# Attention on one core: exponentials written to the PSUM banks of scores already read, and the weighing passes of PE set between the score passes

## Chip, cores and metric

One NeuronCore of a Trainium2 chip. The metric is the time of one launch on the device, in microseconds (us), the median of several runs. Engines: PE multiplies matrices (PEld is its loading of weights), DVE is the vector engine, ACT the scalar engine, POOL is GpSimd, SP issues most of the DMAs.

## What is computed

One block of a "metaformer" on x, 512 channels by 4096 tokens (64 x 64). The channels of each token are normalised, self-attention with relative position bias is added, and then a mixture of eight 512 x 512 matrices, the matrix chosen by the value of the token's first normalised channel:

```python
q, k, v = map(to_heads, split(w_qkv @ ln_c(x)))       # 4 heads of 128
q = q * SCALE
sim = einsum('bhid,bhjd->bhij', q, k) + rel_pos_bias(q, rel_height, rel_width)
out = softmax(sim, axis=-1) @ v
x = x + out
t = x as tokens; t = t + ffn(ln_t(t))                 # one of 8 matrices per token
```

The bias of query i and key j is the sum of one term that depends on the key's column and one that depends on its row.

## The kernel before

Three stages follow each other: `project` (normalise, make q, k, v and the two bias tables), `attend`, and `bin_experts` (the eight matrices). The change is in `attend` (L527 to L889) and in three rings of buffers that `metaformer_block` makes for it (L1302 to L1306).

Products of fp32 accuracy are made of fp16 halves: a number is kept as high half and low half, and `split_product` (L63) issues three matmuls, low x high (L66), high x low (L67), high x high (L68), into one PSUM bank.

`attend` works on 64 blocks (4 heads x 16), each of 256 queries against all 4096 keys. A block has 8 steps; step s = (t, c) takes 128 queries (t = 0, 1) against 1024 keys (c = 0 to 3). Two blocks are a group (512 tokens): q, the bias rows, x and the stored output come by groups, k and v by heads. For one step, in order:

1. POOL (`position`, L700) adds the column term and the row term into `pos`, 128 x 1024, from SBUF to SBUF.
2. PE (`score`, L726) makes the scores of 128 x 1024, in a buffer of two PSUM banks: six matmuls of 512 columns.
3. DVE (`bias`, L821) adds `pos` to the scores, writes `rows[s]` in SBUF, and takes each row's maximum. After steps 3 and 7, L829 and L831 make the maximum over all keys.
4. ACT (`exponent`, L785) takes the exponential of `rows[s]` in place, with the rows' sums, and (`high`, L794) copies it to fp16, the high half of `r_both[c]`.
5. DVE (`low`, L837) subtracts: row times a constant less the high half is the low half of `r_both[c]`.
6. SP (`turn`, L646) issues a DMA transposition of both halves into `p_both`.
7. PE (`weigh`, L743) multiplies with v: 12 matmuls of 256 columns a step, all 96 of a block summed in one PSUM bank. The first weighing of a block needs the transpositions of its steps 0 and 4, the third those of 1 and 5, and so on (L749).

At the end of a block ACT copies the sum out (`copy_out`, L800), PE transposes it (`turn_out`, L763), DVE divides, adds x (L857) and takes statistics (L866), POOL keeps the first column (L710).

Each engine runs its own list, written out by hand as a software pipeline: at step s of block n it does the work of EXP_LAG (4, ACT), LOW_LAG (5, DVE) or WEIGH_LAG (12, PE) steps earlier, found by `behind` (L597). In a step PE does score, then at TURN_STEP the transpositions of the output, then weigh; DVE does low, then bias, then the small operations of a block (steps 5 and 6); ACT does copy_out at step 4, then exponent and high. Engines wait for each other by semaphores: a score waits until the biasing two steps earlier has read its buffer (L734, `SCORES = 2`), `high` until the transposition of four steps earlier has landed (L793), a block's first weighing until ACT has copied the output of two blocks earlier (L746; `o_ps` has two banks, used in turn). SP's list (L669 to L689) has a transposition a step, and in each second block of a group: after step 2 the store of the group before and the load of x, after step 3 four DMAs of bias, after step 4 the load of q. Of the eight PSUM banks scores have four, `o_ps` two, `turn_ps` one.

The lists are a loop of four blocks (L604), after four blocks written out for the start.

## Time and profile before

| | |
|---|---|
| median of 3 runs | 2211.29 us (2209.09 to 2212.02) |
| profiled execution, its own time | 2205.89 us |
| its span | 2203.7 us |
| busy: PE, DVE, POOL, ACT | 1911.7, 1802.3, 1509.5, 1376.5 us |
| granted TensorE clock, mean | 0.964 |
| `attend`, first to last biasing | 367.8 to 1974.5 us |

The span runs from the first to the last instruction of the profiled execution; the execution's own time is 2.2 us more. Busy times overlap, so they don't add up to the span. DVE's and POOL's are durations from the start of an instruction to its end, with anything that holds it up while it runs; a PE matmul's duration is longer than the distance to the next one. In timeline rows the columns are start, duration, engine, line, operation, output<-inputs, and count; a bracket is the idle time before it and what ended that. In rows of busy times they are the stretch, its length, the busy us of PE, PEld, DVE, ACT and POOL (each with its count of instructions), the granted TensorE clock, the DMA share and GB/s.

### The profile page before, as it was taken

The numbers are of one execution on the slowest core, as the hardware profiler recorded it, in microseconds if no ns is written. First come the engines' busy times: TensorE is split into PE (matmuls) and PEld (weight loads), VectorE is DVE, ScalarE is ACT, GpSimd is POOL, SyncE is SP. The second block draws the span as 40 slices with busy tenths as digits, with TensorE's granted clock in tenths as the row PEclk, the third lists the DMA queues.
The fourth block names the chain that finished last, engine by engine and source line by source line (L and its number), as shares of the span: only waits on it lengthen the run. The fifth ranks groups of instructions, "written<-read, shape, count | busy, mean of one in ns | idle before, by whom it ended". The sixth has DMA issues, their size and how long they took to land. (4 is left out here: it accounts for less than half of the span.)

```text
span 2203.7 us, 37360 instructions
## 1 busy us (share of the span) xinstructions
PE 1911.7 (87%) x11684; PEld 1292.2 (59%) x11685; DVE 1802.3 (82%) x2737; ACT 1376.5 (62%) x1827; POOL 1509.5 (68%) x675
## 2 busy tenths in 40 slices
PE   5999998888989888989997898989789988983797
PEld 4777775555555555555654565556455555552676
DVE  5434434999999988999998899999889999996664
ACT  3333333877878667877776687868667787883111
POOL 1000003988989777988996798989778998973454
PEclk9999998999999999999999999999999999995899
DMA  4445447999999999999999999999999999997343
GB/s 150 146 152 165 139 140 204 184 188 184 199 185 197 200 209 181 203 185 192 198 197 208 196 198 184 196 181 206 197 209 185 198 191 188 197 197 199 101 143 100
DMA packets 1221292, 400.65 MB, mean 182 GB/s; under 512 B 1110142, under 2 KB 1200766, under 8 KB 1221248
## 3 DMA queue, kind: packets, MB, share of 16 engines
q1 hardware_dynamic: 1214848, 381.21, 83.9%
q0 software_dynamic: 6400, 18.92, 2.6%
q8 instruction: 19, 0.31, 0.1%
q14 instruction: 25, 0.20, 0.0%
HBM read 72.84 MB, written 60.85 MB: 61 GB/s over the span
## 5 line engine op out<-in xcount | busy, mean ns | idle before, releaser
L700 POOL TENSOR_TENSOR a_pos<-bias_by_column,bias_by_row 128x1024 f32<-128x1024 f32 x512 | 1344.7, 2654 | 539.9 <-SPq L619 334.6
L837 DVE SCALAR_TENSOR_TENSOR a_r<-a_rows,a_r 128x1024 f16<-128x1024 f32 x512 | 845.3, 1651 | 48.1 <-ACT a_r L794 43.2
L785 ACT ACTIVATE a_rows<-a_rows,a_neg_top,scales 128x1024 f32<-128x1024 f32 x512 | 629.6, 1230 | 282.4 <-DVE a_neg_top L831 282.2
L821 DVE CUSTOM_DVE_ANT_0 a_rows<-a_score,a_pos 128x1024 f32<-128x1024 f32 x512 | 620.5, 1212 | 46.0 <-PE a_score L68 33.5
L66 PE MATMUL a_o<-a_p,a_v 128*128 128x256 f16 x2048 | 568.3, 277 | 98.9 <-DMA a_p<-a_r 98.0
L794 ACT ACTIVATE a_r<-a_rows 128x1024 f16<-128x1024 f32 x512 | 541.2, 1057 | 121.6 <-DMA a_p<-a_r 99.5
L68 PE MATMUL a_o<-a_p,a_v 128*128 128x256 f16 x2048 | 568.7, 278 | 0.0
L67 PE MATMUL a_o<-a_p,a_v 128*128 128x256 f16 x2048 | 568.3, 277 | 0.0
L66 PE MATMUL a_score<-k,q 128*128 128x512 f16 x1024 | 400.4, 391 | 106.8 <-DVE a_tops L821 76.8
L67 PE MATMUL a_score<-k,q 128*128 128x512 f16 x1024 | 397.1, 388 | 0.0
L68 PE MATMUL a_score<-k,q 128*128 128x512 f16 x1024 | 395.0, 386 | 0.0
L66 PEld LDWEIGHTS a_o<-a_p,a_v 128*128 128x128 f16 x2048 | 203.1, 99 | 188.1 <-DMA a_p<-a_r 109.0
L67 PEld LDWEIGHTS a_o<-a_p,a_v 128*128 128x128 f16 x2048 | 203.7, 99 | 67.6 <-issue 0.7
L66 PEld LDWEIGHTS a_score<-k,q 128*128 128x128 f16 x1024 | 101.7, 99 | 237.3 <-DVE a_tops L821 135.1
L435 DVE SCALAR_TENSOR_TENSOR p_out<-p_bank,scales,p_out 128x512 f16<-128x512 f32 x96 | 72.0, 750 | 194.8 <-ACT p_out L358 194.8
L68 PEld LDWEIGHTS a_o<-a_p,a_v 128*128 128x128 f16 x2048 | 204.0, 100 | 26.7
L358 ACT ACTIVATE p_out<-p_bank,scales 128x512 f16<-128x512 f32 x96 | 66.0, 687 | 188.0 <-PE p_bank L68 188.0
L68 PEld LDWEIGHTS a_score<-k,q 128*128 128x128 f16 x1024 | 102.2, 100 | 127.4 <-issue 11.0
L67 PEld LDWEIGHTS a_score<-k,q 128*128 128x128 f16 x1024 | 102.4, 100 | 67.7 <-issue 5.3
L66 PE MATMUL p_bank<-p_xhi,p_w_lo 128*128 128x512 f32 x256 | 105.1, 411 | 0.0
L68 PE MATMUL p_bank<-p_xhi,p_w_hi 128*128 128x512 f32 x256 | 101.9, 398 | 0.0
L67 PE MATMUL p_bank<-p_xlo,p_w_hi 128*128 128x512 f32 x256 | 101.8, 398 | 0.0
(144 smaller groups left out, 1744.0 us busy)
## 6 DMA issues: line engine op xcount, KB each, us to landing
rel_products<-p_rel SPq DMA_DIRECT2D x32, 512.0 KB, 3.1
p_x<-x_t SPq DMA_DIRECT2D x8, 1024.0 KB, 6.2
q_halves<-p_out SPq DMA_DIRECT2D x32, 256.0 KB, 2.6
k_halves<-p_out SPq DMA_DIRECT2D x32, 256.0 KB, 2.6
v_halves<-p_out SPq DMA_DIRECT2D x32, 256.0 KB, 2.3
q<-q_halves SPq DMA_DIRECT2D x32, 256.0 KB, 3.7
k<-k_halves SPq DMA_DIRECT2D x16, 512.0 KB, 4.8
a_v<-v_halves SPq DMA_DIRECT2D x16, 512.0 KB, 5.1
```

Source lines behind the costliest of these rows:

```text
L66: pe.matmul(out, w_lo, m_hi, start=first, stop=False)
L67: pe.matmul(out, w_hi, m_lo, start=False, stop=False)
L68: return pe.matmul(out, w_hi, m_hi, start=False, stop=last)
L358: act.activation(half_of(idx, 0), whole_of(idx), ACT.Copy, scale=scale_of(idx)).then_inc(hi_done, 1)
L435: dve.scalar_tensor_tensor(out=half_of(idx, 1), in0=whole_of(idx), scalar=scale_of(idx), in1=half_of(idx, 0), op0=ALU.mult, op1=ALU.subtra ...
L700: pool.tensor_tensor(pos[c][:, :].rearrange("p (x y) -> p x y", y=SIDE), lw[own][:, k, :].unsqueeze(1).to_broadcast([P, CH // SIDE, SIDE]) ...
L785: act.activation(row, row, ACT.Exp, bias=neg_top[:, t:t + 1], scale=scales[:, TRUE_LOGITS:TRUE_LOGITS + 1], accum_out=sums[like % 2][:, t, ...
L794: act.activation(r_both[c][:, 0, :], rows[s][:, :], ACT.Copy, scale=2.0 ** P_UP).then_inc(hi_done, 1)
L821: dve.tensor_tensor_reduce(rows[s][:, :], score_of(s)[:, :], pos[c][:, :], 1.0, -3.0e38, ALU.add, ALU.max, tops[:, t, c:c + 1]) \
L837: dve.scalar_tensor_tensor(out=r_both[c][:, 1, :], in0=rows[s][:, :], scalar=2.0 ** P_UP, in1=r_both[c][:, 0, :], op0=ALU.mult, op1=ALU.su ...
```

## The change

The exponential no longer goes back to `rows[s]` in SBUF. Three PSUM buffers of two banks each (`pair_ps`) serve in turn for scores and for exponentials: the exponentials of step g go to the buffer of the scores of step g + 4, once these have been biased. `high` and `low` read them there. Scores of step g may be written when the lower half of step g - 7 is done. `o_ps` has one bank instead of two, so a block's first weighing waits for the copy of the block just before. On PE the 6 score passes and 12 weighing passes of a step are issued as one score pass, two weighing passes, and so on; the waits of the weighing come behind the first score pass. All lags are one step longer. q and the bias rows have rings of three buffers instead of two, the waits ahead of their loads ask for the group before, and the loop has six blocks instead of four, so that every index of a ring is a constant in it. The arithmetic is the same.

```diff
@@ -528,14 +529,17 @@
            lw, lh, k_loaded, q_loaded, bias_loaded):
     NBLK = HEADS * NBQ
     GROUPS = HEADS * NB
+    LAP = 3 * B // QB
     STEPS = TPQ * CPT
     JPC = CH // P
     PER_GROUP = B // QB
     BEHIND = CPT
-    SCORES = 2
-    EXP_LAG, LOW_LAG, WEIGH_LAG = 4, 5, 12
+    PEELED = 4
+    PAIRS = 3
+    PASSES = 3
+    EXP_LAG, LOW_LAG, WEIGH_LAG = 5, 6, 13
     TILES_PER_STEP = JT // STEPS
-    COPY_STEP, TURN_STEP, ADD_STEP, SEE_STEP, SUM_STEP = 4, 5, 5, 6, 6
+    COPY_STEP, TURN_STEP, ADD_STEP, SEE_STEP, SUM_STEP = 5, 6, 6, 7, 6
...
-        score_ps = [ctx.enter_context(nc.psum_tensor(f"a_score{i}", [P, CH], F32)) for i in range(SCORES)]
-        o_ps = [ctx.enter_context(nc.psum_tensor(f"a_o{i}", [P, B], F32)) for i in range(2)]
+        pair_ps = [ctx.enter_context(nc.psum_tensor(f"a_pair{i}", [P, CH], F32)) for i in range(PAIRS)]
+        o_ps = ctx.enter_context(nc.psum_tensor("a_o", [P, B], F32))
...
-        def score_of(s):
-            return score_ps[s % SCORES]
+        def score_of(like, s):
+            return pair_ps[(like * STEPS + s) % PAIRS]
+
+        def weights_of(like, s):
+
+            return pair_ps[(like * STEPS + s + CPT) % PAIRS]
...
+
+            for n in range(PEELED):
+                one(n, n, n // LAP)
+            with eng.Fori(0, (NBLK - PEELED) // LAP) as m:
+                for i in range(LAP):
+                    one(m * LAP + PEELED + i, PEELED + i, m + (PEELED + i) // LAP)
+            one(NBLK, NBLK, NBLK // LAP)
+            one(NBLK + 1, NBLK + 1, NBLK // LAP)
...
                         if s == 3 and last and group + 2 < GROUPS:
-                            sp.wait_ge(biased, (n + 1) * STEPS + BEHIND)
+                            sp.wait_ge(biased, group * PER_GROUP * STEPS + BEHIND)
                             load_bias(group + 2)
                         if s == 4 and last and group + 2 < GROUPS:
-                            sp.wait_ge(scored, (n + 1) * STEPS)
-                            load_q(sp, q_dram, q_sb[group % 2], group + 2, q_loaded[group % 2])
+                            sp.wait_ge(scored, group * PER_GROUP * STEPS)
+                            ring = (group + 2) % RINGS
+                            load_q(sp, q_dram, q_sb[ring], group + 2, q_loaded[ring])
...
@@ -723,36 +733,44 @@
             @block.tensor
             def _(pe):
-                def score(n, like, s):
+                def wait_score(n, like, lap, s):
                     t, c = divmod(s, CPT)
                     g = n * STEPS + s
                     group = like // PER_GROUP
                     if s == 0 and like % PER_GROUP == 0:
-                        pe.wait_ge(q_loaded[group % 2], 16 * (n // (2 * PER_GROUP) + 1))
+                        pe.wait_ge(q_loaded[group % RINGS], 16 * (lap + 1))
                     if t == 0:
                         pe.wait_ge(k_loaded[c], 16 * (n // NBQ + 1))
-                    pe.wait_ge(biased, g + 1 - SCORES + BEHIND)
+                    if like * STEPS + s >= PAIRS + CPT:
+                        pe.wait_ge(lo_done, g + 1 - PAIRS - CPT)
+                    elif like * STEPS + s >= PAIRS:
+                        pe.wait_ge(biased, g + 1 - PAIRS + BEHIND)
+
+                def score_pass(like, s, i):
+                    t, c = divmod(s, CPT)
+                    half, i = divmod(i, PASSES)
+                    w, m = [(1, 0), (0, 1), (0, 0)][i]
+                    ring = like // PER_GROUP % RINGS
                     q = slice(tile_of(like, t) * P, (tile_of(like, t) + 1) * P)
-                    for half in range(CH // B):
-                        k = slice(c * CH + half * B, c * CH + (half + 1) * B)
-                        out = score_of(s)[:, half * B:(half + 1) * B]
-                        mm = split_product(pe, out, q_sb[group % 2][:, 0, q], q_sb[group % 2][:, 1, q],
-                                           k_sb[:, 0, k], k_sb[:, 1, k], True, True)
-                    mm.then_inc(scored, 1)
-
-                def weigh(n, like, s):
+                    k = slice(c * CH + half * B, c * CH + (half + 1) * B)
+                    return pe.matmul(score_of(like, s)[:, half * B:(half + 1) * B], q_sb[ring][:, w, q], k_sb[:, m, k],
+                                     start=i == 0, stop=i == PASSES - 1)
+
+                def wait_weigh(n, like, s):
                     c = s // 2
-                    if s == 0 and like >= 2:
-                        pe.wait_ge(o_copied, n - 1)
+                    if s == 0 and like >= 1:
+                        pe.wait_ge(o_copied, n)
                     if s % 2 == 0:
                         pe.wait_ge(v_loaded[c], 16 * (n // NBQ + 1))
                         pe.wait_ge(turned[c], 16 * TPQ * (n + 1))
-                    for i in range(TILES_PER_STEP):
-                        j = s * TILES_PER_STEP + i
-                        mm = split_product(pe, o_ps[like % 2][:, 0:QB], v_half(j, 0), v_half(j, 1),
-                                           p_both[like % 2][c][:, j % JPC, :], p_both[like % 2][c][:, JPC + j % JPC, :],
-                                           j == 0, j == JT - 1)
-                    mm.then_inc(weighed, 1)
+
+                def weigh_pass(like, s, i):
+                    c = s // 2
+                    j, i = divmod(i, PASSES)
+                    j += s * TILES_PER_STEP
+                    w, m = [(1, 0), (0, 1), (0, 0)][i]
+                    return pe.matmul(o_ps[:, 0:QB], v_half(j, w), p_both[like % 2][c][:, m * JPC + j % JPC, :],
+                                     start=j == 0 and i == 0, stop=j == JT - 1 and i == PASSES - 1)
                 def turn_out(n, like):
...
@@ -763,15 +781,26 @@
                         mm = pe.transpose(turn_ps[:, own], o_t[:, own], ident[:, :])
                     mm.then_inc(o_turned, 1)
-                def one(n, like):
+                def one(n, like, lap):
+                    scores, weighs = CH // B * PASSES, TILES_PER_STEP * PASSES
                     for s in range(STEPS):
+                        late = behind(n, like, s, WEIGH_LAG)
                         if like < NBLK:
-                            score(n, like, s)
+                            wait_score(n, like, lap, s)
+                        for i in range(scores):
+                            if like < NBLK:
+                                mm = score_pass(like, s, i)
+                                if i == scores - 1:
+                                    mm.then_inc(scored, 1)
+                            if late:
+                                if i == 0:
+                                    wait_weigh(*late)
+                                for k in range(i * weighs // scores, (i + 1) * weighs // scores):
+                                    mm = weigh_pass(late[1], late[2], k)
+                                if i == scores - 1:
+                                    mm.then_inc(weighed, 1)
                         if s == TURN_STEP and like >= 2:
                             turn_out(n - 2, like - 2)
-                        late = behind(n, like, s, WEIGH_LAG)
-                        if late:
-                            weigh(*late)
                 all_blocks(pe, one)
...
@@ -781,8 +810,11 @@
                     t, c = divmod(s, CPT)
                     if c == 0:
                         act.wait_ge(neg_done, n * TPQ + t + 1)
-                    row = rows[s][:, :]
-                    act.activation(row, row, ACT.Exp, bias=neg_top[:, t:t + 1],
+                    if like * STEPS + s + CPT < NBLK * STEPS:
+                        act.wait_ge(biased, n * STEPS + s + CPT + 1 + BEHIND)
+                    else:
+                        act.wait_ge(lo_done, n * STEPS + s + CPT - PAIRS - CPT + 1)
+                    act.activation(weights_of(like, s)[:, :], rows[s][:, :], ACT.Exp, bias=neg_top[:, t:t + 1],
                                    scale=scales[:, TRUE_LOGITS:TRUE_LOGITS + 1],
                                    accum_out=sums[like % 2][:, t, c:c + 1]).then_inc(exp_done, 1)
...
@@ -791,16 +823,16 @@
                     act.wait_ge(exp_done, n * STEPS + s + 1)
                     if t or like:
                         act.wait_ge(turned[c], 16 * (n * TPQ + t))
-                    act.activation(r_both[c][:, 0, :], rows[s][:, :], ACT.Copy, scale=2.0 ** P_UP).then_inc(hi_done, 1)
+                    act.activation(r_both[c][:, 0, :], weights_of(like, s)[:, :], ACT.Copy, scale=2.0 ** P_UP).then_inc(hi_done, 1)
                 def copy_out(n, like):
                     act.wait_ge(weighed, (n + 1) * STEPS)
                     if like >= 1:
                         act.wait_ge(o_turned, n)
-                    act.activation(o_t[:, :], o_ps[like % 2][:, 0:QB], ACT.Copy,
+                    act.activation(o_t[:, :], o_ps[:, 0:QB], ACT.Copy,
                                    scale=scales[:, TRUE_VALUES:TRUE_VALUES + 1]).then_inc(o_copied, 1)
-                def one(n, like):
+                def one(n, like, lap):
                     for s in range(STEPS):
                         if s == COPY_STEP and like >= 2:
                             copy_out(n - 2, like - 2)
...
@@ -819,7 +851,7 @@
                     dve.wait_ge(scored, n * STEPS + s + 1)
                     own_wait(dve, passed)
                     dve.tensor_tensor_reduce(
-                        rows[s][:, :], score_of(s)[:, :], pos[c][:, :],
+                        rows[s][:, :], score_of(like, s)[:, :], pos[c][:, :],
                         1.0, -3.0e38, ALU.add, ALU.max, tops[:, t, c:c + 1]) \
                        .then_inc(biased, 1)
...
@@ -834,7 +866,7 @@
                 def low(n, like, s):
                     c = s % CPT
                     dve.wait_ge(hi_done, n * STEPS + s + 1)
-                    dve.scalar_tensor_tensor(out=r_both[c][:, 1, :], in0=rows[s][:, :], scalar=2.0 ** P_UP, in1=r_both[c][:, 0, :],
+                    dve.scalar_tensor_tensor(out=r_both[c][:, 1, :], in0=weights_of(like, s)[:, :], scalar=2.0 ** P_UP, in1=r_both[c][:, 0, :],
                                              op0=ALU.mult, op1=ALU.subtract).then_inc(lo_done, 1)
                 def denominators(n, like):
...
-            q_sb = [pre.enter_context(nc.sbuf_tensor(f"q{i}", [P, 2, B], F16)) for i in range(2)]
+            q_sb = [pre.enter_context(nc.sbuf_tensor(f"q{i}", [P, 2, B], F16)) for i in range(RINGS)]
...
```

## Rows read from the trace of the kernel before

**Rows 1.** Busy times by stage: two stretches of 16 steps, one behind the other.

```profile
971.25:1016.95 45.70, 41.91 (x283) 27.35 (x284) 44.84 (x69) 36.40 (x48) 43.81 (x17) 1.00 1.04 199
1016.95:1069.72 52.77, 46.75 (x304) 29.19 (x301) 50.43 (x69) 39.54 (x54) 44.87 (x20) 0.97 0.97 188
```

**Rows 2.** Single lines: duration in ns as min/median/max, first and last start.

```profile
L837 DVE SCALAR_TENSOR_TENSOR a_r<-a_rows,a_r x512: 1203/1529/2944, 377.5 to 1985.6; 128x1024 f16<-128x1024 f32 x171
...
L821 DVE CUSTOM_DVE_ANT_0 a_rows<-a_score,a_pos x512: 1208/1211/1226, 367.8 to 1974.5; 128x1024 f32<-128x1024 f32 x171
...
L700 POOL TENSOR_TENSOR a_pos<-bias_by_column,bias_by_row x512: 1892/2880/2963, 364.8 to 1964.9; 128x1024 f32<-128x1024 f32 x171
```

**Rows 3.** Timelines of POOL and DVE, in either rhythm.

```profile
995.93 20.01 POOL L700 TENSOR_TENSOR a_pos<-bias_by_column,bias_by_row 128x1024 f32<-128x1024 f32 x7
...
1036.88 1.21 DVE L821 CUSTOM_DVE_ANT_0 a_rows<-a_score,a_pos 128x1024 f32<-128x1024 f32 x1
...
1038.02 0.47 DVE L866 BATCH_NORM_STATS2 h_stats<-a_o_out 128x128 f32 x2
...
1038.28 1.90 POOL L700 TENSOR_TENSOR a_pos<-bias_by_column,bias_by_row 128x1024 f32<-128x1024 f32 x1 [2.40 <-DVE a_tops L821]
...
1038.67 2.58 DVE L837 SCALAR_TENSOR_TENSOR a_r<-a_rows,a_r 128x1024 f16<-128x1024 f32 x1
```

**Rows 4.** The page's costliest groups: busy us, mean ns, idle before and its releaser.

```profile
L700 POOL TENSOR_TENSOR a_pos<-bias_by_column,bias_by_row 128x1024 f32<-128x1024 f32 x512 | 1344.7, 2654 | 539.9 <-SPq L619 334.6
L837 DVE SCALAR_TENSOR_TENSOR a_r<-a_rows,a_r 128x1024 f16<-128x1024 f32 x512 | 845.3, 1651 | 48.1 <-ACT a_r L794 43.2 <-issue 4.3
...
L794 ACT ACTIVATE a_r<-a_rows 128x1024 f16<-128x1024 f32 x512 | 541.2, 1057 | 121.6 <-DMA a_p<-a_r 99.5
```

**Rows 5.** Timeline of SP: transpositions of steps 2 and 4, and six in a row.

```profile
1014.27 1.75 SPq L646 DMA_TRANSPOSE a_p<-a_r  x1
...
1023.90 1.48 SPq L646 DMA_TRANSPOSE a_p<-a_r  x1
...
1085.96 15.04 SPq L646 DMA_TRANSPOSE a_p<-a_r  x6
```

**Rows 6.** Timeline of PE at a late transposition, and busy times just behind it.

```profile
1028.30 0.28 PE L66 MATMUL a_o<-a_p,a_v 128*128 128x256 f16 x1 [2.77 <-DMA a_p<-a_r]
...
1029.60:1033.00 3.40, 3.40 (x12) 1.62 (x11) 2.06 (x4) 2.99 (x5) 3.40 (x2) 0.50 0.98 199
```

**Rows 7.** Lines of the first stage that read PSUM, from DVE and from ACT.

```profile
L435 DVE SCALAR_TENSOR_TENSOR p_out<-p_bank,scales,p_out x96: 719/750/753, 37.1 to 360.8; 128x512 f16<-128x512 f32 x96
...
L364 ACT ACTIVATE p_rel<-p_relps,scales x32: 1113/1117/1120, 40.6 to 340.5; 128x1024 f32<-128x1024 f32 x32
```

**Rows 8.** Timeline of ACT: an exponential, and the output copy behind its `high`.

```profile
1022.85 1.23 ACT L785 ACTIVATE a_rows<-a_rows,a_neg_top,scales 128x1024 f32<-128x1024 f32 x1
...
1025.16 0.46 ACT L800 ACTIVATE a_o_t<-a_o,scales 128x256 f32<-128x256 f32 x1
```

**Rows 9.** Timeline of PE: the first passes of weigh, score and turn_out, and the biasing.

```profile
1002.75 0.28 PE L66 MATMUL a_o<-a_p,a_v 128*128 128x256 f16 x1
...
1004.07 0.38 PE L66 MATMUL a_score<-k,q 128*128 128x512 f16 x1
...
1005.36 0.38 PE L763 MATMUL a_turn<-identity,a_o_t 128*128 128x128 f32 x2
...
1005.50 1.21 DVE L821 CUSTOM_DVE_ANT_0 a_rows<-a_score,a_pos 128x1024 f32<-128x1024 f32 x1
```

**Rows 10.** Timeline of DVE: a biasing and the lower half behind it, twice.

```profile
1002.66 1.21 DVE L821 CUSTOM_DVE_ANT_0 a_rows<-a_score,a_pos 128x1024 f32<-128x1024 f32 x1
...
1004.24 1.34 DVE L837 SCALAR_TENSOR_TENSOR a_r<-a_rows,a_r 128x1024 f16<-128x1024 f32 x1
...
1032.56 1.23 DVE L821 CUSTOM_DVE_ANT_0 a_rows<-a_score,a_pos 128x1024 f32<-128x1024 f32 x1 [1.18 <-PE a_score L68]
...
1034.23 2.72 DVE L837 SCALAR_TENSOR_TENSOR a_r<-a_rows,a_r 128x1024 f16<-128x1024 f32 x1
```

More of the change, by code:

```diff
@@ L20 @@
 NBQ = T // QB
+RINGS = 3
 JT = T // P
@@ L604, in all_blocks @@
         def all_blocks(eng, one):
-            for n in range(4):
-                one(n, n)
-            with eng.Fori(1, NBLK // 4) as m:
-                for i in range(4):
-                    one(m * 4 + i, 4 + i)
-            one(NBLK, NBLK)
-            one(NBLK + 1, NBLK + 1)
+            for n in range(PEELED):
[5 more added lines that the diff above has]
+            one(NBLK + 1, NBLK + 1, NBLK // LAP)
         with nc.Block() as block:
@@ L629, in load_bias @@
                 def load_bias(group):
-                    load_bias_group(sp, rel_dram, lw[group % 2], lh[group % 2], group, bias_loaded[group % 2])
+                    load_bias_group(sp, rel_dram, lw[group % RINGS], lh[group % RINGS], group, bias_loaded[group % RINGS])
                 def load_x(group):
@@ L695, in position @@
                     t, c = divmod(s, CPT)
-                    own, k = like // PER_GROUP % 2, tile_of(like, t)
+                    own, k = like // PER_GROUP % RINGS, tile_of(like, t)
                     pool.wait_ge(biased, n * STEPS + s + 1)
@@ L799, in copy_out, with one @@
                         act.wait_ge(o_turned, n)
-                    act.activation(o_t[:, :], o_ps[like % 2][:, 0:QB], ACT.Copy,
+                    act.activation(o_t[:, :], o_ps[:, 0:QB], ACT.Copy,
                                    scale=scales[:, TRUE_VALUES:TRUE_VALUES + 1]).then_inc(o_copied, 1)
-                def one(n, like):
+                def one(n, like, lap):
                     for s in range(STEPS):
@@ L867, in statistics, with one @@
                                      o_out[:, tile_of(like, t), :]).then_inc(seen, 1)
-                def one(n, like):
+                def one(n, like, lap):
                     for s in range(STEPS):
```

10 lines of the change are left out of this document (5 added, 5 removed).

## The prediction

> **What bounds the kernel now.** I read the stages first. The attention in the middle of the kernel has 512 steps (64 blocks of 8), and four compute engines share them. In 45.70 us for 16 steps (one group of 512 tokens) PE is busy 41.9, DVE 44.8, ACT 36.4, POOL 43.8, and the DMA share is 1.04 [rows 1]: nothing idle enough to be left out. The next 16 steps take 52.77 with nearly the same busy times. Together 98.47, so a group is 49.2, and 32 x 49.2 = 1575 of the 1606.7 between the first and the last of the 512 biasings (367.8 to 1974.5) [rows 1, 2].
>
> Then the lines. The lower half (L837) takes 1203 ns at best and 2944 at worst, POOL's sum of positions (L700) 1892 to 2963, while the biasing (L821) keeps to 1208 to 1226 [rows 2]. L837 and L700 read two SBUF operands each; L821 reads one, and one from PSUM. In order of time the reader is to see two rhythms: seven sums of POOL without a pause, 20.01 us or 2.86 each; later one that starts first and takes its bare 1.90 (1038.28), and then L837 takes 2.58 (1038.67) [rows 3]. They exclude each other: 845.3 - 512 x 1.203 = 229 us on DVE, 1344.7 - 512 x 1.9 = 372 us on POOL [rows 4].
>
> What tips the order is a late transposition. In every second block SP has six other issues between the transpositions of steps 2 and 4 (a store, a load, four of bias) and that of step 3: 1014.27 to 1023.90, 9.63 us [rows 5]. PE needs step 4 for a block's first weighing and resumes at 1028.30 after 2.77 us of idling; soon the granted clock is 0.50 for 3.4 us (1.2 GHz, not 2.4) [rows 6].
>
> **The change, part by part.**
> *Lower half from PSUM.* It keeps one SBUF input, like L821, so I take the exclusion as gone. Its duration: not below the best SBUF case, 1.20; above, L435 needs 750 ns for 512 columns from PSUM, and 512 more at L821's 1211/1024 make 1.36 [rows 2, 7]. I take 1.24, near L821. POOL comes to 1.9 x 8, some 16 us a block: off the path.
> *ACT.* The exponential writes PSUM, which no row has; the copy reads PSUM: L364 does that in 1.117 against 1.057 from SBUF in L794 [rows 4, 7]. 0.06 either way for each; I keep 2.31 from an exponential's start to what follows its copy (1022.85 to 1025.16) [rows 8]. The Trainium skill (ScalarE: Activation LUTs, "Step-by-step: what each stage is for") calls PSUM the lower-latency destination for ScalarE; no row here shows it, and it would only shorten the copy's wait below.
> *PE.* The passes stay. Twelve weighing passes take 1.32 (1002.75 to 1004.07), six score passes 1.29 (to 1005.36), so a step is 2.61; the two output transpositions add 0.2 a block [rows 9]. What moves is what waits for what. A score pass now waits for the lower half of seven steps back, which DVE runs just ahead of the last biasing before it; it used to wait for the biasing two steps back. With two weighing passes behind each score pass the last one begins 5 x (0.215 + 0.22) = 2.18 after the first instead of 1.08. And the wait for the weights stands behind the first score pass: five of six, and DVE behind them, are queued after it. All six stood ahead of it.
> *One output bank, not two.* A block's first weighing waits until ACT has copied the last block's output (L800), and ACT does that behind an exponential and its copy.
> *Rings of three for q and bias.* The issues keep their places on SP, behind the transpositions of steps 3 and 4; only their waits are met earlier, and what hides that is the transposition ahead of them. Nothing. *Loop of six blocks, not four:* five turns fewer; L837 idles 4.3 us for "issue" in all [rows 4]. Nothing. *Lags one longer:* a step more to fill, +3.
>
> **The sum for a block.** S(s) is PE's start of step s, and S(3) = 0. DVE's chain: the biasing starts 0.35 after the last score pass (5 x 0.215 after 1004.07, then 1005.50) [rows 9], at S + 2.52; 1.14 to DVE's next instruction; 1.24 for the lower half; 0.05 to PE. So S(s+2) >= S(s) + 4.95 + x, with x what DVE does in between: maxima 0.44 (1.58 from 1002.66 to 1004.24, less 1.14), output 0.53 (1032.56 to 1034.23, less 1.14), statistics and sums 0.65 (1038.02 to 1038.67) [rows 3, 10]. In their new steps: 0.44 after 3, some 0.77 after 6, some 0.84 after 7. PE's own: S(s+1) >= S(s) + 2.61.
> S(4) = 2.61, S(5) = 5.39 by the chain (5.22 by PE). Step 5 has the first weighing. Its copy: the biasing of step 3 ends at 2.52 + 1.22 = 3.74, then 0.05 + 2.31, L800's 0.46, 0.05: 6.61, where PE asks at 5.39 + 0.22. **Wait 1.0.** S(6) = 9.00, S(7) = 11.83, and on: S(0) = 14.72, S(1) = 17.62, S(2) = 20.23, S(3) = 22.84. A block is 22.8, and 21.8 without that wait.
> In every second block the same weighing also waits for step 4's transposition. The lower half of step 2 ends 4.95 before S(3); SP issues at -4.87, step 4 follows 9.63 later at 4.76, and PE resumed 4.40 after such an issue [rows 5, 6]: 9.16, where PE asks at 5.61. **Wait 3.55**, with the copy's inside it. It is longer than the 2.77 after which the clock fell, so I let it fall: 3.4 us at half speed, PE without slack, 1.7. Block: 21.8 + 3.55 + 1.7 = 27.1.
> A group is 49.9 against 49.2: +22, filling +3. The boundaries between heads cost 1607 - 1575 = 32 now; the k and v loads keep their places, so that stays. Profiled time 2205.9 + 25 = 2231; the median of the runs is 5.4 above the profiled one: **2236**. The port gives back its time, and two waits on PE, one new and one that now reaches DVE, take it.
>
> **Rivals.**
> (a) *The clock stays up*, the waits as summed. For: the wait may be shorter than I have it. Against: 2.77 was enough to see it fall. Group 48.2: -32 + 3, **2182**.
> (b) *DMA becomes the bound* and covers both waits, DVE and ACT running further ahead than I let them. Six transpositions back to back took 15.04, 2.51 each; the other issues cost 9.63 - 2 x 2.51 = 4.6 [rows 5]. Group 16 x 2.51 + 4.6 = 44.8, with one more load 45.3: -125 + 3, **2089**. Against: in this order on PE scores stand behind the wait.
> (c) *The exclusion stays*, since L837 still reads one SBUF operand and writes one: the change doesn't do what it seems to. At its mean of 1.65 the chain is 5.36 + x, a block 0.6 to 1.5 more, +38 to +96 on my sum: about **2300**. Against: the flat L821, with POOL busy beside it. The Trainium skill (SBUF — State Buffer, "Who interferes with whom") has only instructions with two SBUF inputs contend with a reading GpSimd; rows 2 agree, and by that rule (c) is out.
> The forecast is the slower one of the four with (c); (a) and (b) are faster. It decides at a block's first weighing: waits of 1.0 and 3.5, with the clock, are slower than now; the group breaks even at 0.7 us less.
>
> **How the numbers follow.** Forecast 0.50, (a) 0.20, (b) 0.14, (c) 0.10, sums in between 0.06. Every 0.05 by which a step is mis-sized moves the total by 26, so the forecast alone spans 2200 to 2275. Within 0.2% (4.4 us, about what a measurement of this kernel can tell from no change) 0.07; faster 0.36: (a), (b) and the forecast's lower tail; slower 0.57. The range, 2165 to 2290, takes in (a) and the near part of (c); (b) and a tail are left out.
>
> **What would show it.** Right: L837 flat and below 1.36, L700 at 1.9, POOL's busy time near 1140; at the first weighing 64 waits, near 1.0 on L800 and near 3.5 on the DMA, a granted clock of 0.50 behind the long ones; DVE idle ahead of L821 for PE. Wrong: L837 still spread (c); no wait of PE for the transposition over 1 us (b); a clock of 1.00 through the groups (a); exponentials far from 1.23, or a PE step other than 2.6.

## The result, and the profile after

| | before | after |
|---|---|---|
| median of 4 runs, us | 2210.19 (2204.81 to 2212.02) | 2296.39 (2292.0 to 2297.49) |
| profiled span, us | 2203.7 | 2293.5 |
| first to last of the 512 biasings, us | 1606.7 | 1693.2 (367.3 to 2060.5) |
| mean granted clock | 0.964 | 0.951 |

The ratio is 1.0382 (1.0355 to 1.0409): slower by 86 us, where I had said 26. All of it lies in the attention.

From the page of the changed kernel (line, operation, count | busy us, mean ns | idle before it and its releaser). L710 was L700, L817 the exponential, L853 was L821, L869 was L837, L826 was L794:

```profile
PE 1939.8 (85%) x11684; PEld 1305.1 (57%) x11685; DVE 1601.9 (70%) x2737; ACT 1397.3 (61%) x1827; POOL 1091.3 (48%) x675
...
L710 POOL TENSOR_TENSOR a_pos<-bias_by_column,bias_by_row 128x1024 f32<-128x1024 f32 x512 | 972.8, 1901 | 1040.7 <-DVE a_tops L853 705.6
...
L817 ACT ACTIVATE a_pair<-a_rows,a_neg_top,scales 128x1024 f32<-128x1024 f32 x512 | 618.7, 1208 | 411.3 <-DVE a_tops L853 411.2
L853 DVE CUSTOM_DVE_ANT_0 a_rows<-a_pair,a_pos 128x1024 f32<-128x1024 f32 x512 | 625.1, 1221 | 329.7 <-issue 300.6
L869 DVE SCALAR_TENSOR_TENSOR a_r<-a_pair,a_r 128x1024 f16<-128x1024 f32 x512 | 622.5, 1216 | 53.1 <-issue 43.5
L826 ACT ACTIVATE a_r<-a_pair 128x1024 f16<-128x1024 f32 x512 | 524.4, 1024 | 60.2 <-DMA a_p<-a_r 36.0
```

The port did what was forecast: the lower half is flat at 1216 ns (it had a mean of 1.65 us), POOL's sum takes its bare 1901 [rows 4]. DVE has 223 us less to do in that line, POOL 372. Now they idle. Who waits for whom in the attention (waiting engine and line <- releaser: us, times, longest):

```profile
POOL a_pos L710 <- DVE a_tops L853: 705.6, 499, 10.5
ACT a_pair L817 <- DVE a_tops L853: 411.2, 442, 6.2
DVE a_rows L853 <- issue: 299.1, 257, 7.7
PEld a_pair L756 <- DVE a_r L869: 139.9, 175, 4.7
...
PE a_o L772 <- DMA a_p<-a_r: 110.7, 34, 9.2
...
DVE a_r L869 <- issue: 43.5, 9, 5.3
...
PE a_o L772 <- ACT a_o_t L832: 26.4, 29, 1.1
```

DVE's 299 us of "issue" ahead of the biasing have no releaser in the profile, but in the timelines PE's scores are late each time (one is shown below). The 34 waits for the transposition are half of the blocks, as forecast, and the 29 for the output copy are the other half. The 43.5 us in 9 waits ahead of L869 were 4.3 in all [rows 4]: they are new, and they were not in my sum.

The time by stage, one round of the loop of six blocks (busy us of each engine, granted clock, DMA share, GB/s):

```profile
615.66:665.62 49.96, 45.09 (x292) 28.73 (x292) 41.24 (x69) 37.93 (x50) 30.58 (x18) 0.97 0.99 187
665.62:717.17 51.55, 45.16 (x292) 28.74 (x292) 41.30 (x69) 38.35 (x51) 30.66 (x19) 0.97 1.04 184
717.17:773.75 56.58, 46.54 (x292) 29.26 (x292) 41.34 (x70) 38.80 (x51) 30.77 (x19) 0.94 1.03 187
```

Three groups take 158.1, or 52.7 each, against 49.2 [rows 1]. Block by block, from one block's first biasing to the next, the typical round is 26.4, 23.6, 28.0, 23.6, 27.9, 28.6, with the jump back at its end. The second group, of 51.6, is what the forecast was about (49.9); at the end of the third stands the jump back (28.6 in place of 23.6; the block behind it is 1.6 shorter).

PE at the first weighing of a block, where only the copy is late (start, us, operation, [idle before <- releaser]):

```profile
705.79 0.39 PE L772 MATMUL a_o<-a_p,a_v 128*128 128x256 f16 x2 [0.91 <-ACT a_o_t L832]
```

and at that of the next block, where the transposition is:

```profile
728.12 0.39 PE L756 MATMUL a_pair<-k,q 128*128 128x512 f16 x1 [0.21 <-DVE a_r L869]
732.33 0.61 PE L772 MATMUL a_o<-a_p,a_v 128*128 128x256 f16 x2 [3.82 <-DMA a_p<-a_r]
732.73 0.63 PE L756 MATMUL a_pair<-k,q 128*128 128x512 f16 x1
```

0.91 and 3.82, where I had 1.0 and 3.55. Matmuls of 0.63 instead of 0.38 behind the long wait are the clock at its lower level until 734.9 (granted clock 0.50 between 732.3 and 734.9). DVE in the same stretch:

```profile
726.72 0.21 DVE L863 TENSOR_SCALAR a_neg_top<-a_top,scales 128x1 f32<-128x1 f32 x1
726.85 1.21 DVE L869 SCALAR_TENSOR_TENSOR a_r<-a_pair,a_r 128x1024 f16<-128x1024 f32 x1
727.98 1.21 DVE L853 CUSTOM_DVE_ANT_0 a_rows<-a_pair,a_pos 128x1024 f32<-128x1024 f32 x1
729.12 0.08 DVE L853 DVE_READ_ACCUMULATOR2_ANT a_tops<- 128x1 f32 x1
729.12 1.22 DVE L869 SCALAR_TENSOR_TENSOR a_r<-a_pair,a_r 128x1024 f16<-128x1024 f32 x1
736.20 1.23 DVE L853 CUSTOM_DVE_ANT_0 a_rows<-a_pair,a_pos 128x1024 f32<-128x1024 f32 x1 [5.87 <-issue]
```

The biasing is held for 5.87 us by five score passes that stand behind PE's wait for weights. In a block of 23.6, DVE after steps 6 and 7, where it has no pause:

```profile
659.35 1.22 DVE L853 CUSTOM_DVE_ANT_0 a_rows<-a_pair,a_pos 128x1024 f32<-128x1024 f32 x1 [0.23 <-issue]
...
660.50 0.61 DVE L889 SCALAR_TENSOR_TENSOR a_o_out<-a_turn,a_inv,a_x_own 128x128 f32<-128x128 f32 x2
...
661.29 1.20 DVE L869 SCALAR_TENSOR_TENSOR a_r<-a_pair,a_r 128x1024 f16<-128x1024 f32 x1
662.41 1.22 DVE L853 CUSTOM_DVE_ANT_0 a_rows<-a_pair,a_pos 128x1024 f32<-128x1024 f32 x1
...
664.50 1.21 DVE L869 SCALAR_TENSOR_TENSOR a_r<-a_pair,a_r 128x1024 f16<-128x1024 f32 x1
665.62 1.22 DVE L853 CUSTOM_DVE_ANT_0 a_rows<-a_pair,a_pos 128x1024 f32<-128x1024 f32 x1
```

From biasing to biasing that is 3.06 and 3.21. Last, DVE at the loop's jump back:

```profile
609.22 0.49 DVE L898 BATCH_NORM_STATS2 h_stats<-a_o_out 128x128 f32 x2
614.52 1.23 DVE L869 SCALAR_TENSOR_TENSOR a_r<-a_pair,a_r 128x1024 f16<-128x1024 f32 x1 [4.81 <-issue]
```

DVE's branch is recorded at 609.44 and its next instruction, whatever it is, at 614.37. PE's next score pass follows it, and starts at the lower clock:

```profile
611.62 0.38 PE L772 MATMUL a_o<-a_p,a_v 128*128 128x256 f16 x2
615.80 0.61 PE L756 MATMUL a_pair<-k,q 128*128 128x512 f16 x1 [3.80 <-DVE a_r L869]
```

The page also counts the packets that carry instructions (packets, MB, share of 16 engines); before there were 19 and 25:

```profile
q8 instruction: 103, 1.69, 0.3%
q14 instruction: 74, 0.61, 0.1%
```

### The profile page after: what moved, and what is told of

It reads as the page before. It is cut to its first block and busy times, and to the rows that moved or that the text cites. A ratio compares the mean times of both kernels' runs of the same rounds, so it can differ in the third digit from the quotient of the medians.

```text
span 2293.5 us, 37696 instructions
## 1 busy us (share of the span) xinstructions
PE 1939.8 (85%) x11684; PEld 1305.1 (57%) x11685; DVE 1601.9 (70%) x2737; ACT 1397.3 (61%) x1827; POOL 1091.3 (48%) x675
## 5 line engine op out<-in xcount | busy, mean ns | idle before, releaser
L710 POOL TENSOR_TENSOR a_pos<-bias_by_column,bias_by_row 128x1024 f32<-128x1024 f32 x512 | 972.8, 1901 | 1040.7 <-DVE a_tops L853 705.6
L772 PE MATMUL a_o<-a_p,a_v 128*128 128x256 f16 x6144 | 1200.2, 280 | 137.1 <-DMA a_p<-a_r 110.7
L756 PE MATMUL a_pair<-k,q 128*128 128x512 f16 x3072 | 1196.2, 393 | 130.6 <-DVE a_r L869 89.9
L817 ACT ACTIVATE a_pair<-a_rows,a_neg_top,scales 128x1024 f32<-128x1024 f32 x512 | 618.7, 1208 | 411.3 <-DVE a_tops L853 411.2
L853 DVE CUSTOM_DVE_ANT_0 a_rows<-a_pair,a_pos 128x1024 f32<-128x1024 f32 x512 | 625.1, 1221 | 329.7 <-issue 300.6
L869 DVE SCALAR_TENSOR_TENSOR a_r<-a_pair,a_r 128x1024 f16<-128x1024 f32 x512 | 622.5, 1216 | 53.1 <-issue 43.5
L826 ACT ACTIVATE a_r<-a_pair 128x1024 f16<-128x1024 f32 x512 | 524.4, 1024 | 60.2 <-DMA a_p<-a_r 36.0
L756 PEld LDWEIGHTS a_pair<-k,q 128*128 128x128 f16 x3072 | 308.3, 100 | 242.6 <-DVE a_r L869 139.9
L817 ACT ACTIVATION_READ_ACCUMULATOR a_pair<-a_rows,a_neg_top,scales 128x1 f32 x512 | 95.5, 186 | 0.0
L67 PE MATMUL f_bank<-f_w_hi,f_xflo 128*128 x160 | 67.8, 424 | 3.5 <-DVE f_res L1281 1.6
L69 PEld LDWEIGHTS p_bank<-p_xhi,p_w_hi 128*128 128x128 f32 x256 | 48.6, 190 | 11.9
L67 PEld LDWEIGHTS p_bank<-p_xhi,p_w_lo 128*128 128x128 f32 x256 | 48.6, 190 | 10.8 <-issue 0.2
```

What stands on the lines that cost most here:

```text
L67: pe.matmul(out, w_lo, m_hi, start=first, stop=False)
L69: return pe.matmul(out, w_hi, m_hi, start=False, stop=last)
L710: pool.tensor_tensor(pos[c][:, :].rearrange("p (x y) -> p x y", y=SIDE), lw[own][:, k, :].unsqueeze(1).to_broadcast([P, CH // SIDE, SIDE]) ...
L756: return pe.matmul(score_of(like, s)[:, half * B:(half + 1) * B], q_sb[ring][:, w, q], k_sb[:, m, k], start=i == 0, stop=i == PASSES - 1)
L772: return pe.matmul(o_ps[:, 0:QB], v_half(j, w), p_both[like % 2][c][:, m * JPC + j % JPC, :], start=j == 0 and i == 0, stop=j == JT - 1 an ...
L817: act.activation(weights_of(like, s)[:, :], rows[s][:, :], ACT.Exp, bias=neg_top[:, t:t + 1], scale=scales[:, TRUE_LOGITS:TRUE_LOGITS + 1] ...
```

## The experiments

Medians in us, ratios to the kernel before with 95% intervals. "Group" is the typical time of two blocks. First come six edits of the changed kernel.

**a_order.** The wait for weights back behind the last score pass.

```diff
-                        for i in range(scores):
-                            if like < NBLK:
-                                mm = score_pass(like, s, i)
...
-                            if late:
-                                if i == 0:
-                                    wait_weigh(*late)
...
+                        if like < NBLK:
+                            for i in range(scores):
+                                mm = score_pass(like, s, i)
+                            mm.then_inc(scored, 1)
...
+                        if late:
+                            wait_weigh(*late)
```

> The changed kernel with one part undone: on PE the six score passes of a step stand together, and the wait for the weights and the twelve weighing passes behind them. Theory (waits at the first weighing reach DVE because five score passes are queued behind them, and the last score pass is late in its step): the chain of DVE shortens from 4.95 to 3.85 us over two steps and stops binding, the copy's wait vanishes, a block nears PE's own 21.1 and a group 46 to 47 in place of 52.7: some 2140 to 2170 us. Rival (the ring of three banks, a score that waits for the lower half of seven steps back, sets the pace whatever the order on PE): within 30 us of the changed kernel's 2296. Either way the exponentials, copies and lower halves keep their durations.

Measured 2202.48, 0.9976 (0.9957 to 0.9994): 94 us less than the change whole, and the most that one of its parts gives back. But it missed the 2140 to 2170: blocks of 21.1 to 21.6 still alternate with 25 to 28, since PE goes on waiting for the transposition. It missed the rival too (within 30 us of 2296). So the order is the part whose undoing gives back most, and not the only loss.

**a_straight.** The loop over blocks written out.

```diff
-            with eng.Fori(0, (NBLK - PEELED) // LAP) as m:
-                for i in range(LAP):
-                    one(m * LAP + PEELED + i, PEELED + i, m + (PEELED + i) // LAP)
+            for n in range(PEELED, NBLK):
+                one(n, n, n // LAP)
```

> The changed kernel with the loop of six blocks written out (64 blocks in a row, no jump back). Theory (each jump back costs: DVE idles some 4.9 us and PE some 1.9 with nothing that they wait for while code is fetched): 10 rounds at 3.5 us net, 2250 to 2265 us, and the steps 47 to 0 of a round lose their 8.2 and 4.5 us. Rival (the idle time at the jump is covered, since PE would wait for the transposition there anyway): 2285 to 2300.

Measured 2254.01, 1.0215 (1.019 to 1.0239), as the theory had it. The nine jumps back of ten rounds are worth 42 us. Without them the groups are 23.6 + some 27.8 but for the heads' boundaries.

**a_nocopywait.** `copy_out` reads the identity instead of `o_ps`, and the wait on `o_copied` goes; the attention's result is left out of the output.

```diff
-                    if s == 0 and like >= 1:
-                        pe.wait_ge(o_copied, n)
...
-                    act.activation(o_t[:, :], o_ps[:, 0:QB], ACT.Copy,
+                    act.activation(o_t[:, :].rearrange("p (a b) -> p a b", a=TPQ),
+                                   ident[:, :].unsqueeze(1).to_broadcast([P, TPQ, P]), ACT.Copy,
```

> The changed kernel, but the copy of a block's output reads the identity matrix in SBUF instead of the output bank, and the first weighing no longer waits for it (the attention's result is left out). Theory (the single output bank costs a block without a late transposition some 1.2 us): those blocks go from 23.6 to 22.4, the others stay near 27.9: 2250 to 2265 us. Rival (the first weighing waits for the transpositions in every block, and the copy only seems to release it): within 8 us of 2296.

Measured 2271.97, 1.0277 (1.0242 to 1.0312): 24 less. Both ranges were missed. The 23.6 blocks became 22.5, so in the blocks where nothing longer covers it the single output bank costs 1.1, near the 1.0 of the forecast; but many of the long blocks of 27.9 grew to between 28.6 and 29.4, so 24 us is less than 32 times 1.1.

**a_sp.** The bias DMAs go behind the transposition of step 5 and the q load behind that of step 6, so that the transposition of step 4 has no more of them ahead of it.

```diff
-                        if s == 3 and last and group + 2 < GROUPS:
+                        if s == 5 and last and group + 2 < GROUPS:
...
-                        if s == 4 and last and group + 2 < GROUPS:
+                        if s == 6 and last and group + 2 < GROUPS:
```

> The changed kernel with SP's four bias DMAs moved from behind the transposition of step 3 to behind that of step 5, and q's from step 4 to step 6. Theory (the long wait of every second block is for the transposition of step 4, late because of those issues): it is issued some 6 us after that of step 2 in place of 9.6, PE stops waiting for it beyond the copy, and the clock stays up: those blocks go from 27.9 to 24 or 25: 2170 to 2205 us. Rival (the DMA engines are saturated, so the time only moves to a later weighing): 2270 to 2296.

Measured 2235.62, 1.0126 (1.0095 to 1.0157): 61 less. That lies between the two ranges. Most of the 28 blocks became 24; those that end in the jump take up to 31.8.

**a_sbuf.** The exponentials back in the SBUF rows, all else as changed.

```diff
-                    act.activation(weights_of(like, s)[:, :], rows[s][:, :], ACT.Exp, bias=neg_top[:, t:t + 1],
+                    act.activation(rows[s][:, :], rows[s][:, :], ACT.Exp, bias=neg_top[:, t:t + 1],
...
-                    dve.scalar_tensor_tensor(out=r_both[c][:, 1, :], in0=weights_of(like, s)[:, :], scalar=2.0 ** P_UP, in1=r_both[c][:, 0, :],
+                    dve.scalar_tensor_tensor(out=r_both[c][:, 1, :], in0=rows[s][:, :], scalar=2.0 ** P_UP, in1=r_both[c][:, 0, :],
```

> The changed kernel with only the exponentials undone: they go back to the rows in SBUF, and the fp16 copy and the lower half read them there; banks, waits, order on PE, rings and loop stay. Theory (the port was worth a good deal, and the change's other parts took more than that): the lower half spreads again from 1203 to 2900 ns, the sums of positions go back to 2.7 us, and since the lower half now stands in the chain between DVE and PE at every step the whole gets slower by 60 to 130 us: 2355 to 2425. Rival (the exclusion was cover, not cost: DVE waits for PE anyway in the new order): 2290 to 2320.

Measured 2408.46, 1.0897 (1.0841 to 1.0954): 112 more than the change, and in the theory's range. In its page both lines are slow again:

```profile
L710 POOL TENSOR_TENSOR a_pos<-bias_by_column,bias_by_row 128x1024 f32<-128x1024 f32 x512 | 1300.9, 2559 | 763.6 <-DVE a_tops L853 429.3
...
L869 DVE SCALAR_TENSOR_TENSOR a_r<-a_rows,a_r 128x1024 f16<-128x1024 f32 x512 | 820.6, 1603 | 50.8 <-issue 43.1
```

So moving the exponentials is right in itself: with all its other parts in place, this one is worth 112 us.

**a_order_straight, a_order_sp_straight.** The edits above in twos and threes.

> The changed kernel with score passes ahead of weighing passes and the loop written out, SP's order as it is. Theory (the parts add): order -94 and loop -42 from 2296: 2155 to 2165 us, and then the later bias issues gave nothing beside them, since 2175 was measured with all three. Rival (each part frees only what the next wait allows): 2175 to 2200, in which the late transposition still stands in every second block.

> The changed kernel with three parts undone or moved together: score passes ahead of the weighing passes, bias and q issued two steps later on SP, the loop written out. Theory (port free, the three costs of the change are the order on PE, the late transposition and the jump back; they add up): the group comes to PE's 2 x 21.1 or the DMA's 45.3, so 2095 to 2125 us, below both kernels. Rival (the DMA engines, about 2.5 us for a transposition and 3.4% busier than their mean, bind well before: whatever is taken off PE's waits comes back as waits of ACT for the transposition): 2140 to 2160 us, the sum of the parts not reached.

Measured 2175.22, 0.9857 (0.9789 to 0.9925), and 2175.01, 0.9838 (0.9787 to 0.9889). The first stands at the lower edge of its rival (2175 to 2200), the second missed both its ranges. Groups of 48.4 and 48.6: the moved issues, worth 61 alone, are worth nothing beside the other two. What they take off PE's waits for the transposition (136.2 to 92.1 us) comes back as ACT's, which wait for a transposition to have read `r_both` (200.5 to 260.5). So the parts don't add.

**a_all.** These three, and the store of the output and the load of x behind step 7.

```diff
-                        if s == 2 and last and group >= 1:
+                        if s == 7 and last and group >= 1:
```

> The version with the order undone, the loop written out and bias and q two steps later, and the group's store and load of x moved from behind step 2 to behind step 7. Theory (the transpositions of steps 2 to 5 are what the weighing needs first, and nothing should stand among them): the waits of PE for the transposition, 92 us there, halve: 2140 to 2165. Rival (the DMA is simply full: 16 transpositions at 2.5 and the rest make 45 to 46 a group, and ACT waits for whichever comes late): 2168 to 2182.

Measured 2283.33, 1.0336 (1.0263 to 1.0409): a miss by over 100. DVE's residual sum of the next output waits for the late store, 234.6 us in all, and PE waits up to 9.6 behind DVE. A store is not free to go late because nobody in the loop reads what it writes: the buffer that it reads is wanted.

**b_straight, b_loop6, b_loop12.** Now the kernel before, with its loop alone changed: written out; six blocks with rings of three; twelve blocks with rings of two.

```diff
-            with eng.Fori(1, NBLK // 4) as m:
-                for i in range(4):
-                    one(m * 4 + i, 4 + i)
+            for n in range(4, NBLK):
+                one(n, n)
```

```diff
-            with eng.Fori(1, NBLK // 4) as m:
-                for i in range(4):
-                    one(m * 4 + i, 4 + i)
+            with eng.Fori(0, (NBLK - 4) // LAP) as m:
+                for i in range(LAP):
+                    one(m * LAP + 4 + i, 4 + i, m + (4 + i) // LAP)
```

```diff
-            with eng.Fori(1, NBLK // 4) as m:
-                for i in range(4):
-                    one(m * 4 + i, 4 + i)
+            with eng.Fori(0, (NBLK - 4) // 12) as m:
+                for i in range(12):
+                    one(m * 12 + 4 + i, 4 + i)
```

> The kernel before with its loop of four blocks written out. Theory (a jump back costs it 0.3 us of DVE and turns the order of DVE and POOL once a round, 2 us in each of 15 rounds; its code of four blocks stays in the engines' buffers, so it has no wait for code at the jump): 2175 to 2200 us. Rival (written out, its code must be fetched the whole way, and that costs as much as the jumps): 2205 to 2230.

> The kernel before with only the rings of three for q and bias and the loop of six blocks, as in the change. Theory (a loop of six blocks is longer than what the engines keep of their code, so each jump back waits some 5 us for code on DVE): ten jumps at 4 to 5 us, against fifteen at 2: 2215 to 2240 us. Rival (the wait at the jump belongs to the new order on PE): 2195 to 2212.

> The kernel before with a loop of twelve blocks instead of four, rings of two and every wait as they were. It tells the two halves of the run with a loop of six apart: the rings of three, or the length of the loop. Theory (the length: code that no longer stays in the engines' buffers is fetched the whole way, and every jump back waits for it): between the kernel written out, 2266, and the loop of six, 2283, since it has five jumps and not ten: 2262 to 2285 us, with instruction packets near 100 and not 44. Rival (the rings of three and their earlier waits on SP): 2200 to 2220 us.

Measured 2265.61, 1.0253 (1.02 to 1.0307); 2282.85, 1.0317 (1.026 to 1.0373); 2273.59, 1.0309 (1.0237 to 1.0381). Only the last came as expected. b_straight missed both its ranges (2175 to 2200, 2205 to 2230), b_loop6 as well (2215 to 2240, 2195 to 2212). The loop of six with its rings, and the same work in it, makes the kernel before 73 us slower. A loop of twelve with rings of two costs 63: it is the loop, not the rings. And without any jump it is slow too, so the jump's wait isn't all of it.

**b_sp, b_sp_straight, b_sp_loop6, a_sp_straight.** Two causes were considered for that: long code costs by itself, or it only loses an order in which the jump of the loop of four spares every second group the late transposition. In these four the late transposition is mended by the issues of a_sp, so that the second cause is gone or nearly so; the loop is of four, written out, and of six. The last one is the changed kernel with both edits.

> The kernel before with SP's bias and q issues two steps later, behind the transpositions of steps 5 and 6. Theory (in the kernel before, too, what tips DVE and POOL into the slow order is the transposition of step 4, late once in four blocks, and the rest is PE's 2.77 us and the clock): the long block of each round, 29, comes to 23 or 24: 16 x 5, 2120 to 2145 us. Rival (the jump back and the DMA's own pace tip the order anyway, or the issues now delay the transpositions of steps 6 and 7 as much): 2190 to 2211.

> The kernel before with the bias DMAs issued behind step 5 and the query transposition behind step 6, and the loop over pairs written out, so no jump back. Theory (longer code costs only by what it does to the order of the late transposition; that order is already mended by the moved issues, which alone gave 2131.95): at or below 2132, about 2100 to 2110, the 1.9 us at each of some 15 jumps being gone. Rival (code that is used once costs by its fetching itself, through DMA share or waits for instructions): 2150 or more.

> The kernel before with the bias DMAs behind step 5 and the query transposition behind step 6, with rings of three and a loop of six blocks. Theory (each jump back of the long loop waits some 4 to 5 us for its code, 10 of them, against 15 of 1.9 us in the loop of four): 2145 to 2180 against the 2131.95 of the loop of four. Rival (the long loop costs only by the order of the late transposition, which the moved issues mend): 2120 to 2135.

> The changed kernel with the bias DMAs behind step 5, the query transposition behind step 6 and the loop over pairs written out: the change without its long loop and without the late transposition. Theory (its group is 23.6 + 23.8 us, against 46.6 of the kernel before with the same issues): about 2150 to 2175. Rival (the transpositions only get slower when asked for more closely, and the full DMA engines set the pace): 2190 or more.

Measured 2131.95, 0.9664 (0.9597 to 0.9731); 2180.53, 0.9887 (0.9832 to 0.9943); 2213.49, 1.0017 (0.9986 to 1.0049); 2190.18, 0.9921 (0.9897 to 0.9945). b_sp is in its theory's range. My theory of the order falls: with it mended, written out costs 49 us where nothing was expected, and the loop of six 82, more than either range gave it. Without the mending they were 55 and 73. So long code costs even then. a_sp_straight stands at the edge of the rival's 2190, with groups of 23.5 + 24.6 and more: it is within 10 us of the kernel before with the same two edits. b_sp beats both kernels, by two numbers changed in the one before.

What it costs by can be read in two places. The jump: in b_sp DVE's next instruction follows the branch by 0.3 us at all 14 jumps back, in the changed kernel by 4.3 to 5.5 at all nine, in b_sp_loop6 by 3.8 to 5.5, and there ACT's by 3.5 to 5.7. In the changed kernel ACT goes on after 0.2 to 0.3. And the transfers: b_sp fetches instructions while it starts and nearly none in its loop,

```profile
q8 instruction: 19, 0.31, 0.1%
q14 instruction: 25, 0.20, 0.0%
```

b_sp_straight to its end:

```profile
q8 instruction: 85, 1.39, 0.2%
q14 instruction: 67, 0.55, 0.1%
```

0.2% looks like nothing. But a packet of q8 has 16 KB and takes one of the 16 engines for about 1 us, and a transposition, 2048 packets on all 16, ends with its last one. From the packets' records, for the transpositions between 400 and 1900 us (their number and mean duration in us, first packet to last):

```text
                 no instruction packet within   a 16 KB one within   an 8 KB one
b_sp                     472, 2.58                   8, 3.15            19, 2.70
b_sp_straight            358, 2.54                  75, 3.26            50, 2.68
b_sp_loop6               322, 2.55                 102, 3.35            46, 2.62
after                    342, 2.57                  87, 3.29            20, 2.62
```

In b_sp_straight that is 75 x 0.72 + 50 x 0.14 = 61 us of longer transpositions, where the kernel lost 49. That is an estimate: in a full queue the start of a transposition isn't sharp, and set by the landings of the one before it gives 1.0 to 1.4 us for a packet of 16 KB in place of 0.57 to 0.8. The landings by themselves say the same in kind: in b_sp the last of a transposition's 16 comes 0.14 us behind the first without a packet, 1.07 with one of 16 KB. And ACT, which waits for a transposition to have read `r_both`, waited 83.5 us in b_sp and 202.3 in b_sp_straight:

```profile
ACT a_r L794 <- DMA a_p<-a_r: 83.5, 81, 4.3
```

```profile
ACT a_r L793 <- DMA a_p<-a_r: 202.3, 165, 5.8
```

The sizes are of one order. The blocks point the same way. Of the 25 first blocks of a group from the fifth group on, the heads' first left out, 24 take 22.3 or 23.0 in b_sp, where no packet of 16 KB falls any more; in b_sp_straight 21 of them take 24.9 to 26.3. But b_sp_straight lacks the jumps too, and no run took the packets away and left the code long, so for the written-out loop this mechanism is argued from the records and not shown by an experiment.

## Why the prediction was wrong

The sign was right, the size not: 86 us, where the range ended at 80. Step by step:

- *Lower half from PSUM:* right, 1.216 for my 1.24, POOL 1901 ns; POOL's busy time 1091, near the 1140. Rival (c) is out by the first sight of L869, and a_sbuf prices the port at 112 us. The Trainium skill (SBUF — State Buffer, "Who interferes with whom") says that an instruction of DVE with two SBUF inputs contends with one of GpSimd that reads SBUF, and one with a single SBUF input, outside the modes that use both ports, doesn't. The runs agree both ways: L869 and L710 at 1216 and 1901 ns with one, at means of 1603 and 2559 with two (a_sbuf).
- *ACT:* right. 1208 ns for the exponential to PSUM against 1230, and 1024 for the copy from PSUM against 1057 in L794. The Trainium skill (ScalarE: Activation LUTs, "Step-by-step: what each stage is for") calls PSUM the lower-latency destination; the trace agrees, by 2% for the exponential.
- *One output bank:* right, 0.9 measured, 1.0 forecast; a_nocopywait gives 24 us.
- *The wait for weights with scores behind it:* right, 3.8 measured, 3.55 forecast, and the clock fell. From the biasing of step 4 on, the block takes 4.2 more than its neighbour (27.8 and 23.6), as forecast (27.1 and 22.8). a_order and a_sp price it: 94 and 61, and the two overlap. Rival (a) is out by those matmuls of 0.6 us. Rival (b) needed scores that run on; it comes near where they do (b_sp: 46.6 a group, my bound 45.3).
- *The sum for a block,* first failed step. I chained DVE's work as biasing, lower half, score pass, two steps on, and left out its shortest circle: biasing, what lies between, lower half, next biasing, 1.14 + x + 1.14. With my own x of 0.77 and 0.84 that is 3.05 and 3.12 after steps 6 and 7, where I let S advance by 2.83 and 2.89. Measured from biasing to biasing (medians of the blocks of 23.6): 3.06 and 3.21, the latter with an x of 0.95, and 3.95 across the copy's wait, where my sum has 2.78 and 1.0. A block is 23.6, not 22.8, and a long one 27.8, not 27.1: 0.7 x 64 = 45 us. No run prices this term by itself.
- *"Loop of six blocks, not four: five turns fewer; ... Nothing":* the step that failed outright, a term put at nothing. I counted turns by what a turn cost in the loop of four, which moves nearly no instruction packets while it runs. Written out the change is 42 us faster, and in the kernel before this edit alone is 73 slower. The Trainium skill (Runtime: NRT & Kernel Launch, "Instruction fetch mechanics") has a rule for it: most engines keep two blocks of 256 instructions, and a taken branch to one that is no longer kept waits for a DMA. DVE's jumps agree in kind: 0.3 us with 241 records in a round of four blocks, about 5 with 359 in one of six. The records don't show where the limit lies: both counts are under the 512 of two such blocks, and ACT goes on at once with 314 in the changed kernel and waits with 266 in b_sp_loop6. I had not weighed the rule. The section also calls the cost of going from one block of straight code to the next mostly hidden. Written out, the kernel before lost 55 us and b_sp 49, with a DMA share near 1, so here straight code was not free.
- The two failed steps add up to the round: 6 x 0.7 of the block's sum and about 4 at the jump make 8.2, and three groups took 158.1 where 149.7 were forecast, some 83 us in ten rounds. Filling and the heads' boundaries came out some 22 cheaper than I had them, which leaves the 60.

Put the other way: with the same loop the two kernels differ by 10 to 13 us. Written out 2254 against 2266, in loops of six 2296 against 2283, with the issues moved and written out 2190 against 2181. The port's 112 us are spent again on the change's other parts: the order of PE (94) and the copy's wait (24) were measured, DVE's circle was not. By this comparison 73 of the 86 us belong to the loop. But a_order, with the loop of six still in it, is level with the kernel before as well (2202), so the parts overlap and no share is one part's alone. The changed kernel in a loop of four wasn't tried: its three buffers come round only every three blocks.

## What to carry to other kernels

Before a loop's body is made longer, or the loop written out, look at what its jump costs now and at the instruction packets in the queues' table. Here six blocks in place of four cost an engine 3.5 to 5.7 us at a turn, and the loop written out cost about 50 us without any turn. When a wait is moved ahead of other work in one engine's order, price everything behind it, on this engine and on those that it feeds. Moving the late transfer itself (b_sp: two numbers, 3.4%) can be worth more than the port that the change was for. And in a sum over a pipeline write down every circle, the shortest one on a single engine first.

## What the runs showed of the hardware that I had not expected

- A jump back: 0.3 us to DVE's next instruction with four blocks in the loop, 4.3 to 5.5 with six (the changed kernel).
- A transposition with an instruction packet of 16 KB inside took 3.26 us on average, one without 2.54 (b_sp_straight).
- The exponential is 22 ns faster to PSUM than to SBUF and the copy 33 ns faster from it, each for 128x1024; the lower half is 13 ns slower with one operand from PSUM (1216, at best 1203 before).
- PE's clock: after the two waits of 3.8 us shown above its matmuls took 0.61 to 0.64 instead of 0.38, for 2.5 us from 732.33; behind waits of 0.9 they didn't.
